# Another issue order on every engine of a gated delta-rule layer with a 4-bit feed-forward

### What is the reference?

```python
# gated delta-rule attention, chunked
qkvz = x @ W_qkvz                                # 256 -> 8 heads * (q, k, v, z) * 128
conv = silu(depthwise_conv(q|k|v, conv_w, taps=4))
beta, g = sigmoid(b_), -exp(A_log) * softplus(a_ + dt_bias)      # b_, a_ from x @ W_ba
q, k = l2norm(q), l2norm(k)
tri = tril((k*beta) @ k.T * decay, -1)
Tm = solve_triangular(eye + tri, eye)            # inverse of a unit triangle, per chunk and head
v_new, k_cum = Tm @ (v*beta), Tm @ (k*beta*exp(g))
# per chunk: v_n = v_new - k_cum @ S; out = (q*exp(g)) @ S + attn @ v_n; S = S*exp(g_last) + k'.T @ v_n
h = norm_weight * rms(out) * silu(z)
x = layernorm(x + h @ W_out)
# feed-forward, inputs and weights rounded to FP4 values in blocks of 16
hh = silu(fq(x) @ fq(w_gate).T) * (fq(x) @ fq(w_up).T)           # 256 -> 704
x = layernorm(x + fq(hh) @ fq(w_down).T)
```

### Which lines change?

The lists of ORDER are replaced on PE, ACT, DVE and POOL; SP's list, the operations, the buffers and the waits stay. Steps move within the list, some banks change, and the place at which a tile's pass begins moves a little (`down.0-2`, `qs.1.1-1`, `ds.1.0-1`, `o.1.0-1` are now in the next pass). No function changes. The part of the PE list from the level-16 blocks to `y`, with the steps of weights left out, reads

and the diff, cut to the PE list and the matching part of ACT's:

```diff
 ORDER = {
     "PE": """
...
-        conv.0+1@6 XX.0.2@7 P.1.2@3 conv.1+1@0 conv.2+1@2 wt.7@4 conv.3+1@5 XX.1.2@1 P.0.4@3 z.0.1@0 vt.0.0@1 P.1.4@7
-        ks.0.0@6 conv.4+1@1 conv.5+1@4 XX.0.4@2 XX.1.4@0 wt.8@3 conv.6+1@3 kq.0.0@0 conv.7+1@7 wt.9@6 P.0.8@5 P.1.8@1
-        xq.0-1@6 conv.8+1@4 gate.0.0-1@2 XX.0.8@1 XX.1.8@5 vt.0.1@1 conv.9+1@0 up.0.0-1@6 P.0.16@2 conv.10+1@5
-        gate.0.1-1@3 conv.11+1@1 XX.0.16@2 wt.10@6 P.1.16@4 up.0.1-1@6 conv.12+1@7 P32.0@3 XX.1.16@2 conv.13+1@6
-        qs.0.1@0 kq.0.1@2 X32.0@4 wt.11@5 P32.1@3 conv.14+1@5 ks.0.1@0 X32.1@1 gsum+1@3 P64.0@4 P64.1@0 X64.0@2 X64.1@0
-        ks.1.0@6 conv.15+1@7 sumsq.0.0+1@2 y.0.0@3 vt.1.0@1 sumsq.0.1+1@4 y.0.1@0 o.0.0@3 hq.0.0-1@1 wt.0+1@2 o.0.1@5
...
+        P.0.2@7 wt.5@3 conv.23@6 z.0.0@2 xT+1@4 P.1.2@7 XX.0.2@1 ba+1@7 conv.0+1@3 conv.1+1@5 XX.1.2@4 conv.2+1@1
+        conv.3+1@6 z.0.1@4 P.0.4@3 P.1.4@0 wt.6@2 vt.0.0@7 conv.4+1@4 conv.5+1@0 ks.0.0@3 XX.0.4@5 XX.1.4@1 conv.6+1@2
+        vt.0.1@7 xq.0-1@3 conv.7+1@6 P.0.8@0 wt.7@5 P.1.8@1 conv.8+1@4 gate.0.0-1@0 kq.0.0@3 XX.0.8@5 XX.1.8@7
+        conv.9+1@5 up.0.0-1@6 conv.10+1@2 wt.8@6 P.0.16@7 up.0.1-1@3 conv.11+1@0 wt.9@3 XX.0.16@1 gate.0.1-1@4 P.1.16@5
+        qs.0.1@1 conv.12+1@4 conv.13+1@7 XX.1.16@0 P32.0@1 ks.0.1@6 conv.14+1@5 P32.1@3 X32.0@0 kq.0.1@2 X32.1@4 wt.10@3
+        P64.0@0 gsum+1@3 sumsq.0.0+1@4 P64.1@7 X64.0@1 wt.11@7 X64.1@6 y.0.0@0 conv.15+1@2 vt.1.0@1 y.0.1@0 wt.0+1@7
...
     "ACT": """
...
-        silu.4+1 diag.0 P32.0 conv.12+1 XX.1.16 conv.13+1 qs.0.1 diag.1 P32.1 X32.0 X32.1 silu.5+1 P64.0 P64.1 X64.0
-        gsum+1 conv.14+1 X64.1 sumsq.0.0+1 conv.15+1 y.0.0 vt.1.0 y.0.1 hq.0.0-1 sumsq.0.1+1 sumsq.1.0+1 norm.0
...
+        gate.0.1-1 diag.0 qs.0.1 conv.12+1 conv.13+1 XX.1.16 P32.0 diag.1 P32.1 X32.0 X32.1 silu.5+1 P64.0 P64.1
+        conv.14+1 X64.0 gsum+1 y.0.0 conv.15+1 sumsq.0.0+1 y.0.1 vt.1.0 X64.1 sumsq.0.1+1 hq.0.0-1 norm.0 sumsq.1.0+1
...
```

More of the change, by code:

```diff
@@ L82 @@
     "PE": """
-        o.1.1-1@5 wt.5@7 hq.1.0-2@7 kk.0.0@3 conv.21@4 z.1.1-1@7 hq.1.1-2@5 kk.0.1@3 wt.6@5 ds.1.1-1@6 down.1-2@1
-        kk.1.0@7 hT.1.0-1@4 hT.1.1-1@5 kk.1.1@3 proj.1-1@2 conv.22@1 z.0.0@5 conv.23@4 qs.0.0@3 xT+1@5 P.0.2@7 ba+1@5
-        conv.0+1@6 XX.0.2@7 P.1.2@3 conv.1+1@0 conv.2+1@2 wt.7@4 conv.3+1@5 XX.1.2@1 P.0.4@3 z.0.1@0 vt.0.0@1 P.1.4@7
-        ks.0.0@6 conv.4+1@1 conv.5+1@4 XX.0.4@2 XX.1.4@0 wt.8@3 conv.6+1@3 kq.0.0@0 conv.7+1@7 wt.9@6 P.0.8@5 P.1.8@1
-        xq.0-1@6 conv.8+1@4 gate.0.0-1@2 XX.0.8@1 XX.1.8@5 vt.0.1@1 conv.9+1@0 up.0.0-1@6 P.0.16@2 conv.10+1@5
@@ L88 @@
-        gate.0.1-1@3 conv.11+1@1 XX.0.16@2 wt.10@6 P.1.16@4 up.0.1-1@6 conv.12+1@7 P32.0@3 XX.1.16@2 conv.13+1@6
-        qs.0.1@0 kq.0.1@2 X32.0@4 wt.11@5 P32.1@3 conv.14+1@5 ks.0.1@0 X32.1@1 gsum+1@3 P64.0@4 P64.1@0 X64.0@2 X64.1@0
-        ks.1.0@6 conv.15+1@7 sumsq.0.0+1@2 y.0.0@3 vt.1.0@1 sumsq.0.1+1@4 y.0.1@0 o.0.0@3 hq.0.0-1@1 wt.0+1@2 o.0.1@5
-        vt.1.1@1 sumsq.1.0+1@0 conv.16+1@3 wt.1+1@5 ds.0.0@7 conv.17+1@4 kq.1.0@0 z.1.0@2 xq.1-1@6 hq.0.1-1@7
-        conv.18+1@5 gate.1.0-1@6 up.1.0-1@3 sumsq.1.1+1@7 sumsq.2.0+1@4 wt.2+1@0 gate.1.1-1@1 sumsq.2.1+1@3 up.1.1-1@6
@@ L93 @@
-        hT.0.0@1 kq.1.1@7 conv.19+1@2 qs.1.0@0 ds.0.1@1 wt.3+1@1 hT.0.1@6 y.1.0@3 sumsq.3.0+1@4 proj.0@7 ks.1.1@4
-        wt.4+1@0 o.1.0@5 ds.1.0@0 sumsq.3.1+1@2 down.0-1@6 y.1.1@7 conv.20+1@2 qs.1.1@1""",
-    "ACT": """
-        hT.1.0-1 hT.1.1-1 conv.22 z.0.0 xT+1 conv.23 qs.0.0 silu.9 gexp+1 conv.0+1 XX.0.2 conv.1+1 silu.10 XX.1.2
-        conv.2+1 silu.11 conv.3+1 vt.0.0 z.0.1 conv.4+1 conv.5+1 XX.0.4 XX.1.4 conv.6+1 conv.7+1 silu.0+1 xq.0-1 XX.0.8
-        gate.0.0-1 conv.8+1 vt.0.1 XX.1.8 conv.9+1 conv.10+1 silu.1+1 silu.2+1 gate.0.1-1 conv.11+1 silu.3+1 XX.0.16
-        silu.4+1 diag.0 P32.0 conv.12+1 XX.1.16 conv.13+1 qs.0.1 diag.1 P32.1 X32.0 X32.1 silu.5+1 P64.0 P64.1 X64.0
-        gsum+1 conv.14+1 X64.1 sumsq.0.0+1 conv.15+1 y.0.0 vt.1.0 y.0.1 hq.0.0-1 sumsq.0.1+1 sumsq.1.0+1 norm.0
-        decay.0+1 vt.1.1 conv.16+1 conv.17+1 xq.1-1 hq.0.1-1 gate.1.0-1 silu.6+1 sumsq.1.1+1 silu.7+1 gate.1.1-1
-        conv.18+1 z.1.0 sumsq.2.0+1 hT.0.0 sumsq.2.1+1 hT.0.1 conv.19+1 sumsq.3.0+1 silu.8+1 qs.1.0 y.1.0 decay.1+1
-        decay.2+1 sumsq.3.1+1 y.1.1 qs.1.1 conv.20+1 hq.1.0-1 decay.3+1 conv.21+1 norm.1 hq.1.1-1 z.1.1""",
@@ L104 @@
-    "DVE": """
[L105 to L117, removed]
@@ new lines @@
+        down.0-2@7 qs.1.1-1@1 kk.0.0@0 o.1.0-1@5 hq.1.0-2@3 conv.21@7 hq.1.1-2@4 o.1.1-1@5 z.1.1-1@6 down.1-2@1 wt.3@1
+        ds.1.0-1@7 conv.22@5 ds.1.1-1@3 hT.1.0-1@0 kk.0.1@6 wt.4@7 hT.1.1-1@4 kk.1.0@0 proj.1-1@1 kk.1.1@0 qs.0.0@3
+        P.0.2@7 wt.5@3 conv.23@6 z.0.0@2 xT+1@4 P.1.2@7 XX.0.2@1 ba+1@7 conv.0+1@3 conv.1+1@5 XX.1.2@4 conv.2+1@1
+        conv.3+1@6 z.0.1@4 P.0.4@3 P.1.4@0 wt.6@2 vt.0.0@7 conv.4+1@4 conv.5+1@0 ks.0.0@3 XX.0.4@5 XX.1.4@1 conv.6+1@2
+        vt.0.1@7 xq.0-1@3 conv.7+1@6 P.0.8@0 wt.7@5 P.1.8@1 conv.8+1@4 gate.0.0-1@0 kq.0.0@3 XX.0.8@5 XX.1.8@7
@@ new lines @@
+        conv.9+1@5 up.0.0-1@6 conv.10+1@2 wt.8@6 P.0.16@7 up.0.1-1@3 conv.11+1@0 wt.9@3 XX.0.16@1 gate.0.1-1@4 P.1.16@5
+        qs.0.1@1 conv.12+1@4 conv.13+1@7 XX.1.16@0 P32.0@1 ks.0.1@6 conv.14+1@5 P32.1@3 X32.0@0 kq.0.1@2 X32.1@4 wt.10@3
+        P64.0@0 gsum+1@3 sumsq.0.0+1@4 P64.1@7 X64.0@1 wt.11@7 X64.1@6 y.0.0@0 conv.15+1@2 vt.1.0@1 y.0.1@0 wt.0+1@7
+        o.0.0@7 sumsq.0.1+1@4 wt.1+1@1 o.0.1@3 ks.1.0@0 sumsq.1.0+1@5 hq.0.0-1@6 ds.0.0@4 vt.1.1@1 sumsq.1.1+1@6
+        kq.1.0@0 conv.16+1@3 conv.17+1@2 z.1.0@5 xq.1-1@7 kq.1.1@0 hq.0.1-1@1 y.1.0@6 ds.0.1@4 gate.1.0-1@7 gate.1.1-1@5
@@ new lines @@
+        up.1.0-1@0 hT.0.0@7 conv.18+1@5 up.1.1-1@3 sumsq.2.0+1@7 qs.1.0@1 hT.0.1@2 sumsq.2.1+1@0 ks.1.1@3 conv.19+1@4
+        proj.0@2 wt.2+1@3 sumsq.3.0+1@0 y.1.1@3 conv.20+1@2 sumsq.3.1+1@6""",
+    "ACT": """
+        hT.1.0-1 silu.9 hT.1.1-1 conv.22 qs.0.0 conv.23 xT+1 gexp+1 conv.0+1 conv.1+1 XX.0.2 XX.1.2 silu.10 conv.2+1
+        silu.11 conv.3+1 z.0.0 silu.0+1 z.0.1 vt.0.0 conv.4+1 conv.5+1 silu.1+1 conv.6+1 XX.0.4 XX.1.4 xq.0-1 conv.7+1
+        silu.2+1 vt.0.1 gate.0.0-1 XX.0.8 conv.8+1 conv.9+1 XX.1.8 silu.3+1 conv.10+1 conv.11+1 XX.0.16 silu.4+1
+        gate.0.1-1 diag.0 qs.0.1 conv.12+1 conv.13+1 XX.1.16 P32.0 diag.1 P32.1 X32.0 X32.1 silu.5+1 P64.0 P64.1
+        conv.14+1 X64.0 gsum+1 y.0.0 conv.15+1 sumsq.0.0+1 y.0.1 vt.1.0 X64.1 sumsq.0.1+1 hq.0.0-1 norm.0 sumsq.1.0+1
+        vt.1.1 sumsq.1.1+1 xq.1-1 decay.0+1 conv.16+1 silu.6+1 z.1.0 hq.0.1-1 conv.17+1 gate.1.0-1 silu.7+1 gate.1.1-1
+        hT.0.0 decay.1+1 sumsq.2.0+1 conv.18+1 hT.0.1 conv.19+1 decay.2+1 sumsq.2.1+1 qs.1.0 y.1.0 sumsq.3.0+1
+        sumsq.3.1+1 y.1.1 conv.20+1 silu.8+1 decay.3+1 qs.1.1 conv.21+1 hq.1.0-1 hq.1.1-1 norm.1 z.1.1""",
@@ new lines @@
+    "DVE": """
+        ds.0.0-1 scan.1 gated.0-1 kq.1.1-1 tap.8.0 scan.2 tap.8.1 wq.3.0 up.1.0-2 tap.8.2 wt.1 wq.3.1 ds.0.1-1 up.1.1-2
+        quant_h.1.0-2 quant_h.1.1-2 ks.1.1-1 quant_h.1.2-2 scan.3 wq.4.0 wq.4.1 quant_h.1.3-2 tap.9.0 proj.0-1 wt.2
+        norms tap.9.1 down.0-2 tap.9.2 o.1.0-1 kk.0.0 ln2.0-2 o.1.1-1 tap.10.0 tap.10.1 tap.10.2 out.0-2 norm.1-1 wq.5.0
+        down.1-2 gated.1-1 ln2.1-2 wq.5.1 ds.1.0-1 kk.0.1 ds.1.1-1 kk.1.0 out.1-2 wt.3 egn ln.0-1 wt.4 first.0 proj.1-1
+        kk.1.1 P.0.2 wq.6.0 first.1 wt.5 tap.11.0 tap.11.1 P.1.2 wq.6.1 tap.11.2 gates.0+1 x1.0-1 tap.0.0+1 ln.1-1
+        tap.0.1+1 tap.0.2+1 quant_x.0.0-1 wq.7.0 tap.1.0+1 P.0.4 quant_x.0.1-1 P.1.4 wq.7.1 quant_x.0.2-1 tap.1.1+1
+        XX.0.2 quant_x.0.3-1 wt.6 XX.1.2 tap.1.2+1 tap.2.0+1 ks.0.0 tap.2.1+1 tap.2.2+1 XX.0.4 gates.1+1 P.0.8 gates.2+1
+        tap.3.0+1 tap.3.1+1 wt.7 gates.3+1 wq.8.0 P.1.8 XX.1.4 tap.3.2+1 wq.8.1 tap.4.0+1 wo kq.0.0 gates.4+1 gates.5+1
+        P.0.16 wt.8 tap.4.1+1 XX.0.8 x1.1-1 wt.9 up.0.0-1 tap.4.2+1 XX.1.8 tap.5.0+1 wq.9.0 XX.0.16 P.1.16 up.0.1-1
+        tap.5.1+1 tap.5.2+1 wq.9.1 tap.6.0+1 XX.1.16 quant_h.0.0-1 tap.6.1+1 tap.6.2+1 wt.10 ks.0.1 quant_h.0.1-1
+        wq.0.0+1 quant_h.0.2-1 quant_h.0.3-1 kq.0.1 quant_x.1.0-1 wt.11 quant_x.1.1-1 tap.7.0+1 wq.0.1+1 wq.1.0+1
+        tap.7.1+1 tap.7.2+1 quant_x.1.2-1 o.0.0 o.0.1 wq.1.1+1 wq.2.0+1 ks.1.0 wt.0+1 quant_x.1.3-1 norm.0 scan.0+1
+        kq.1.0 wq.2.1+1""",
@@ L118 @@
     "POOL": """
-        nk kt.0.0 quant_x.0.4-1 rstd.0.1-1 quant_h.0.4-1 kt.0.1 kt.1.0 quant_x.1.4-1 ff.0 kt.1.1 quant_h.1.4-1 sel.0+1
-        ecc.0+1 sel.1+1 sel.2+1 sel.3+1 ecc.1+1 rstd.1.0-1 ecc.2+1 ff.1 rstd.0.0 unit.0.0+1 unit.0.1+1 rstd.1.1-1
-        ecc.3+1 unit.1.0+1 unit.1.1+1""",
+        quant_x.0.4-1 rstd.0.1-1 kt.1.0 quant_h.0.4-1 quant_x.1.4-1 ff.0 sel.0+1 sel.1+1 kt.1.1 quant_h.1.4-1 ecc.0+1
+        sel.2+1 ecc.1+1 kt.0.0+1 kt.0.1+1 rstd.1.0-1 ecc.2+1 unit.0.0+1 ff.1 nk+1 rstd.1.1-1 sel.3+1 ecc.3+1 unit.0.1+1
@@ L122 @@
+        unit.1.0+1 rstd.0.0 unit.1.1+1""",
     "SP": """
```

### What does the profiler show before the change?

The page is one execution under the profiler, slowest core; times in us unless marked ns, Lnnn a source line. Parts: engine busy times, 40 slices in busy tenths (PEclk is TensorE's granted clock), DMA queues, the critical chain, the costliest instruction groups (busy, mean ns, idle before and its releaser), DMA issues.

```text
span 3587.9 us, 133795 instructions
## 1 busy us (share of the span) xinstructions
PE 3451.7 (96%) x56652; PEld 2896.1 (81%) x56652; DVE 2860.6 (80%) x7828; ACT 2443.6 (68%) x7681; POOL 1138.2 (32%) x1133
## 2 busy tenths in 40 slices
PE   5899999999999999999999999999999999999996
PEld 3678888888888888888888888888888888888874
DVE  7878778888888888888888777878877888788864
ACT  4566777666777766677766677666777666777751
POOL 0123332323332333332232332233332333332332
PEclk7999999999999999999999999999999999999998
DMA  3000000000000000000000000000000000000000
GB/s 99 19 9 20 20 16 19 17 12 20 20 18 17 19 16 14 20 20 14 20 14 14 20 20 14 20 14 14 20 20 15 17 12 20 19 16 19 17 8 6
DMA packets 53054, 67.12 MB, mean 19 GB/s; under 512 B 8168, under 2 KB 35688, under 8 KB 52456
## 3 DMA queue, kind: packets, MB, share of 16 engines
q1 hardware_dynamic: 52456, 58.57, 5.4%
HBM read 49.90 MB, written 8.65 MB: 16 GB/s over the span
## 4 chain that ended last, share of the span: by engine, by line
PE 80%; ACT 12%; DVE 4%; issue 2%; POOL 1%; DMA 0%; SPq 0%; POOLq 0%; DVEq 0%; ACTq 0%
PE bank L512 17%; PE bank L655 8%; PE bank L640 6%; PE bank L537 6%; PE bank L556 5%; PE bank L612 5%; PE bank L665 4%; PE bank L569 4%; ACT XTF L703 4%; PE bank L577 4%; PE bank L624 3%; PE bank L618 3%; PE bank L630 3%; PE bank L519 3%; ACT XW L703 2%; PE bank L605 2%
## 5 line engine op out<-in xcount | busy, mean ns | idle before, releaser
L512 PE MATMUL bank<-xT,wq 128*128 128x262 f32 x3072 | 827.8, 398 | 20.1 <-DVE wgu L1145 7.5
L934 DVE SCALAR_TENSOR_TENSOR qk<-bank,cw,qk 128x256 f32<-128x256 f32 x1536 | 641.9, 472 | 133.6 <-ACT qk L703 133.4
L360 POOL TENSOR_TENSOR qy<-qy,qm 128x256 f32<-128x256 f32 (+1 forms) x128 | 154.1, 1204 | 1829.9 <-DVE qm L358 1829.9
L512 PEld LDWEIGHTS bank<-xT,wq 128*128 128x128 f32 x3072 | 553.9, 195 | 118.5 <-issue 18.3
L703 ACT ACTIVATE qk<-bank,cw 128x256 f32<-128x256 f32 x512 | 241.8, 472 | 195.9 <-PE bank L512 194.1
L934 DVE SCALAR_TENSOR_TENSOR vv<-bank,cw,vv 128x256 f32<-128x256 f32 x768 | 326.4, 469 | 56.1 <-ACT vv L703 56.1
L655 PE MATMUL bank<-wgu,xqT 128*128 128x352 f32 x1024 | 354.5, 470 | 1.9 <-ACT xqT L703 1.0
L755 ACT ACTIVATE bank<-bank 128x128 f32<-128x128 f32 x1024 | 271.6, 265 | 81.9 <-PE bank L519 77.9
L612 PE MATMUL bank<-S,qk 128*128 128x128 f32 x2048 | 283.8, 283 | 0.0
L556 PE MATMUL bank<-qk 128*128 128x128 f32 x2048 | 276.7, 279 | 6.3 <-DVE MK L1048 4.3
L612 PEld LDWEIGHTS bank<-S,qk 128*128 128x128 f32 x2048 | 269.2, 195 | 15.8
(11 more groups left out here) (165 smaller groups left out, 7810.8 us busy)
## 6 DMA issues: line engine op xcount, KB each, us to landing
E<-gate_rows SPq DMA_DIRECT2D x128, 256.0 KB, 3.3
xin<-in_L_attn_x_dram SPq DMA_DIRECT2D x32, 256.0 KB, 2.8
out_dram<-x SPq DMA_DIRECT2D x64, 128.0 KB, 1.7
wq<-in_L_attn_W_qkvz_dram SPq DMA_DIRECT2D x8, 512.0 KB, 7.3
wo<-in_L_attn_W_out_dram SPq DMA_DIRECT2D x1, 1024.0 KB, 7.3
gate_rows<-gT SPq DMA_DIRECT2D x32, 8.0 KB, 1.3
cst<-in_constants_dram SPq DMA_DIRECT2D x1, 464.0 KB, 3.3
hh<-in_L_ffn_w_gate_dram SPq DMA_DIRECT2D x2, 176.0 KB
```

What stands on the lines that cost most here:

```text
L360: step(behind().tensor_tensor(y, y, m, ALU.add))
L512: last = pe.matmul(ps[:, 0:NB * (HALO + P)], wq[:, k, col:col + D], xT[:, par, k, :, :], start=(k == 0), stop=(k == CB - 1))
L934: dve.scalar_tensor_tensor(out=a, in0=src[:, :, k:k + P], scalar=cw[:, j, k:k + 1], in1=a, op0=ALU.mult, op1=ALU.add).then_inc(conv_tapped ...
```

### How long did it take before?

| | before |
|---|---|
| median of 3 runs | 3600.95 us (3591.0 to 3604.7) |
| profiled execution, its own time | 3589.65 us |
| profiled execution, span of the trace | 3587.9 us |
| PE busy | 3451.7 us, 96% |
| PE weight loads busy | 2896.1 us, 81% |
| DVE busy | 2860.6 us, 80% |
| ACT busy | 2443.6 us, 68% |
| POOL busy | 1138.2 us, 32% |
| granted TensorE clock, mean | 0.978 |
| PE share of the chain that ended last | 80% |

### Faster or slower?

Change in run time: +0.64%.

The new order is slightly slower: 3609.03 us, the median of 11 runs (3600.45 to 3621.37), against 3586.32 us for the kernel before in 11 runs (3565.99 to 3604.70). The ratio is 1.0064, with a 95% interval of 1.0042 to 1.0085, so that it is small but clear of the noise. The three runs of the kernel before that were known at first (median 3600.95) were a high draw out of these 11.

What follows compares the result with a forecast made beforehand. The PE bounds the kernel, busy 99.71 us of 100 late in the run. From 3601 us it took 23 off for the clock, added 4 for waits and took 4 off for more falls: 3578 us, range 3555 to 3604.

Steps and rivals of the forecast that it cites:

- new waiting in a tile: Between steps moved closer together, such as P64.0 right behind X32.1: 0.1 to 0.2 us more waiting per tile, about 4 us.
- strongest way to the other side: ACT and DVE copies too late for the inverse's closer steps, 1 us in 32 tiles, falls stay: 3630 us; slower had 0.12.
- The clock: From X32.1 to X64, shorter stretches without a full product stop most falls (8 of 32 tiles, 3 us each): 20 to 24 us less.
- one place only: The clock falls only at the X64 runs and the ks and conv behind them, losing about 3 us in such a tile.
- The reference point: Whole kernel: start from 3601 us, 4 us less because timed runs lie 11 us above the profiled one, perhaps with more falls.
- The start: Start of the run, PE busy 52.46 of 100 us: moves a few us either way, weights' steps later, pass begins elsewhere.
- Changes between small and full products: In each tile on the PE: their count stays at 13 to 14, with no time put on it.

### Why was the prediction wrong?

The forecast was faster by 0.6%, 3578 us; the kernel became 0.6% slower, 3609.03 us, outside the range of 3555 to 3604.

**The main cause: new waits of the PE in every tile, mostly for a PSUM bank or a block that DVE or ACT has not finished with.** This is the step that failed. The prediction allowed 0.1 to 0.2 us of new waiting in a tile, 4 us in all, and saw it at P64.0; the traces have about 0.8 us, 24 us in all. The waits over the steady part (from the level-8 blocks of tile 1 to those of the last tile), without the pauses called issue and without single waits, first of the kernel before, then of the kernel after; columns are line, what it waited for, us in total, times and longest:

```profile
PE bank L605 <- ACT XW L703: 4.6, 29, 0.2
```

```profile
PE bank L569 <- DVE XX L1016: 10.0, 31, 0.5
PE bank L524 <- DVE W L1056: 7.9, 17, 0.5
PE bank L504 <- DMA xin<-in_L_attn_x_dram: 5.6, 10, 1.1
PE bank L599 <- ACT XW L703: 4.8, 25, 0.2
PE bank L512 <- ACT XX L703: 3.9, 25, 0.2
```

The wait that the prediction saw is there (L599, 0.2 us), and it about replaces one of 0.16 us at X64.0 which is gone (L605). Not seen were four others: P.0.2 without the transposes of xT ahead of it, which used to give DVE time for its own transpose (L569, some 0.3 us in every tile); ba behind P.1.2 in the same bank (L524, 0.48 us in 17 tiles of 31); the transposes of xT, which wait for the load of x in ten further tiles (L504, 0.3 to 1.1 us; one such wait of 0.8 us before); and conv.2 in the bank of XX.0.2 (L512, 0.15 us). Where none of the pauses called issue fell, a tile at the full clock went from 105.6 to 106.4 us.

With another bank for ba alone, the kernel took 3593.73 us, 15.3 us less than the changed kernel. With the waits of ba, P.0.2 and conv.2 all taken away it took 3584.22 us, 24.8 us less, which is the time of the kernel before again (3582.76 us in the same runs, ratio 1.0011 with an interval of 0.9988 to 1.0035). The changed kernel was timed in other runs than these two, with the kernel before 3.6 us higher; with that taken off, the two gains are 11.7 and 21.3 us. So with these waits gone the loss is gone. It is not faster than the kernel before, although its steady part has only 31 us at 1.2 GHz, against 61: in the profiled executions that part is 9.9 us shorter, but what lies ahead of it is 10.1 us longer. The wait for the load of x, which stayed at 5.7 us, was taken away in no run.

The prediction named copies that come too late, by 1 us in a tile, as its strongest way to the other side. That size is about what came, but it went with falls of the clock that all stay, and most of them went. The Trainium skill, in Perfetto Trace Analysis, section Optimizing Tensor Performance, advises that independent matmul groups "should rotate through different PSUM banks" so that the reading of one overlaps the next group's products. The trace agrees: ba in the bank of P.1.2 gives up just this, for 0.48 us in each of 17 tiles.

**The clock: right in mechanism, a little large in size.** The prediction said that the clock falls where the PE has 64x64 tiles for long, and that full work between the two P64 would stop it. In the kernel before, the falls at P64.1 and X64 came with 0.16 us or less of idle time in the 5 us ahead of each: the PE was busy, but with small tiles. In the changed kernel none is left there. Moving the transposes of sumsq.0.0 alone into the kernel before brought its steady part from 61 to 7 us at 1.2 GHz, and its time to 3571.15 us, 11.6 us less; taking the work between the two P64 out of the changed kernel cost some 19 us, with 13 falls there, ahead of which the PE was idle for 0.06 us at most. But the changed kernel still has 27 us at the low clock, where a gain of 20 to 24 us asks for 13 to 21. The prediction had the clock fall at one place only; it falls as well behind pauses that the profile calls issue, one of 2.19 us in XX.0.2, and once with no more than ba's new wait of 0.47 us ahead of it. Over the whole run the mean granted clock hardly rose, from 0.979 (median of 25 runs) to 0.980 (of 11); in the traces the start lost part of what the steady part won.

At half a microsecond lost per microsecond at 1.2 GHz, an estimate, the steady part got (61 - 27) / 2 = 17 us back, against 24 us of waits, so that it should be 7 us longer; in the two profiled executions it is 7.5 us longer. Of the other 12 us between these two (19.4 us in all), 8.8 lie ahead of it and 3.1 behind.

**The reference point.** The sum began at 3601 us, the median of the three runs known then, and took off another 4 us because these seemed to have more falls to lose. 25 further runs had a median of 3582.76 us and went from 3563 to 3600, the granted clock going with them from 0.986 to 0.974. So there was less to win than the sum had: the run of 3563 us, by its clock of 0.986, can have hardly a fall left in the steady part, as the kernel with sumsq moved had 7 us at the low clock there with a mean of 0.985.

**The start: not sized.** The prediction let it move a few us either way. The profiled execution reaches the level-8 blocks of tile 1 8.8 us later than before (245.87 against 237.12 us), although those of tile 0 come 7.5 us earlier. The windows, of the kernel before and then of the kernel after, with length, PE busy, clock, DMA and GB/s:

```profile
120.00:180.00 60.00, 49.78 (x1131) 0.94 0.06 16
180.00:245.00 65.00, 60.32 (x1074) 1.00 0.04 11
```

```profile
120.00:180.00 60.00, 48.45 (x1025) 0.80 0.06 17
180.00:245.00 65.00, 59.34 (x830) 0.97 0.05 14
```

From 120 to 180 us the clock is 0.80 instead of 0.94, which is 0.14 x 60 = 8.4 us of full-speed time. The PE waits there mostly for DVE, in both kernels, and is idle for 11.6 us against 10.2; why the clock is lower was not taken apart. The kernel with three waits taken away is as late at tile 1 as the changed one (247.26 us), which fits with its not being ahead of the kernel before.

**Changes between small and full products: right.** The count of stretches of small products per tile went from 13 to 14. One more is worth about 0.1 us: a conv takes 0.99 us from its start to the next step's behind small tiles and 0.89 us behind full ones. The Trainium skill, in TensorEngine Tiling (Array Packing), section Key Properties, says that changing the tiling mode drains the TensorE; the 0.1 us in this trace agree with a cost of that kind.

### What carries over to other kernels?

When the engine that bounds a kernel is 99% busy in its steady part, an order has little to give and much to lose: go through each pair of steps that share a PSUM bank, and each pair that depend on each other through another engine, and compare the time between them with that engine's finishing time, before counting any gain. Four places here, of 0.15 us to about 0.5 us, repeated in 10 to 31 tiles, outweighed a real gain from the clock. A move for the clock's sake is best made alone: one step moved in the old order won 11.6 us, where the whole new order lost 23. Take the starting time from enough runs: the 37 us between the fastest and the slowest run of the kernel before went with its granted clock.

### What did the runs show of the hardware that was not expected?

The granted clock fell to 1.2 GHz with the PE never idle for over 0.16 us ahead of it, in stretches of 64x64 products, and in another order with 0.06 us at most. With four transposes of 128x128 (0.58 us to the start of the next step) in their midst it fell in no such stretch of the steady part, in four kernels. The falls are chance in part: the kernel before had them in 8 of 32 tiles of one execution, and its runs spread over 1%.

The PE also makes pauses of up to 2.4 us which nothing in the profile explains (issue), mostly within or next to runs of 32x32 products; they sum to about 27 us before and 30 us after. Their cause stays open.
